# Two row strips of the TensorE array for the two score products, expert slots in four pieces, and a combine's gathers between masks

## The chip, the cores and the metric

The kernel runs on one core of a Trainium2 chip. The metric is the device time of one execution in microseconds. TensorE (PE) multiplies and transposes into PSUM, VectorE (DVE), ScalarE (ACT) and GpSimd (POOL) do the rest, and SP issues most DMAs. Each engine works through its own instructions in order; semaphores tie them together.

## The reference

One block of a transformer with adaptive norms over x of shape (16, 512, 256), all in f32:

```python
h = _layernorm(x, axis=-1) * (1 + ca) + sa
x = x + ga * _L0_attn_ref(h, L0_attn_w_qkv, L0_attn_w_proj, L0_attn_b_proj)   # 16 heads of 16, rope, causal
h = _layernorm(x, axis=-1) * (1 + cb) + sb
x = x + gb * _L0_ffn_ref(h, ...)     # 16 experts, 2 of 4 groups, the best 4 of them per token
return x
```

An expert is `(silu(h @ w_gate.T) * (h @ w_up.T)) @ w_down.T` with 128 inner channels, weighted by the router's score.

## The kernel before

The 16 batches run one after the other. Each has an **attention** of eight head pairs and a **tail**.

*Scores.* A head's q and k are stacked in 64 rows (a high part, the rest below it, and the row maximum). `QT` holds two heads one above the other, [128, 8 pairs, 512]. `KT` has a plane for each of the 16 heads in which the other head's 64 rows are zero, so that a matmul over all 128 rows gives one head's scores; a memset clears it once. Two products are made of each head. An **S fill** (`fill_s`, L546) makes scores by query tile in one of two banks of `ps_s`, adds the causal mask with a bf16 matmul (L549), and DVE takes the row maxima (`row_max`, L1181, L1184). The seventh fill of a pair transposes the maxima (L542), and DVE adds them to `QT` (L1207). A **T fill** (`fill_t`, L561) makes transposed scores with the maxima inside, in one of two banks of `ps_t`; ACT takes the exp (L941) into `probs`, POOL zeroes the upper triangle (L1688, L1691), and `values` (L583) multiplies with V, with four heads in four groups of 32 columns of the array. S fills run two pairs ahead of T fills, so pairs 6 and 7 make none; those of pairs 0 and 1 of the next batch stand at the end of a tail. There are three T fills and three S fills per head. The order of all this is written out by hand in `attention` and `tail` of each engine.

*Experts.* Four batches form a part. Their tokens are scattered by POOL into `sorted_x` (L1711, 16 indirect DMAs per batch, four before the masks of each of pairs 0 to 3 of the next batch). While a later part is in attention, the sorted rows pass through the experts in 40 **slots** (duos) per part, two tiles of 128 rows each. On PE a slot is `slot_a` (`a_transposes` of the slot before, L619; `gate_up`, L611, which first reads the offsets of both tiles' weights from SBUF into registers, L606) and `slot_b` (`x_transposes` of the next, L595; `down` of the one before, L628). ACT does tanh and the copies (L931, L955), DVE `gate` and `up` (L1215, L1222). `PAIR_ORDER` and `TAIL_ORDER` place ten slots per batch: six in pairs 1, 3, 6, 6, 7, 7 and four in the tail (five and five in the first batch of a part). Batches 0 to 3 have none. The last part's 40 slots run alone, behind batch 15.

*Combine.* In batches 8 to 15 the results of batches 0 to 7 are put together, in four token tiles each: four indirect gathers (L1727), `weigh` on DVE (L1230, L1233), `add_stream` on POOL (L1738, L1741), a load and a store on SP. Tiles 0 and 1 are gathered behind the masks of pairs 4 and 5, tiles 2 and 3 in the tail. What is left (batches 8 to 15) is combined beside and behind the last slots.

*Tail.* Output transposes (L767), qkv of the next batch (L737, L740), rope, `stack` transposes (L756) with their copies to `QT` and `KT` on ACT (`stack_out`; a KT bank takes two copies of 64 rows), projection (L785), residual and norm (L1255, L1260), `h2_transposes` (L794), router (L801) and its many small steps on DVE (`route`), and S fills. Half slots stand at `tail_unit(2u)` and `tail_unit(2u+1)` for tail slot u.

Of the kernel before, what the change touches and what calls it, by code (L numbers as in the profile page):

```python
# [9 lines left out]
F32 = mybir.dt.float32  # L10
# [6 lines left out]
P = 128  # L17
# [17 lines left out]
S_FILLS = 7  # L35
# [33 lines left out]
TAIL_ORDER = (5, 1, 3, 7, 0, 4, 2, 6)  # L69
# [78 lines left out]
def build(nc, x, wqkv, wproj, bproj, rw, rbias, wex, ct, wmod, cosq, sinq, tril_bias, ident, zeros, iota, tile_no, region,  # L148
# [5 lines left out]
    with ExitStack() as ctx:  # L154
# [39 lines left out]
        KT = sb("KT", [P, HEADS, SEQ], F32R)  # L194
# [179 lines left out]
        def _(sp):  # L374
# [98 lines left out]
            def batch(b):  # L473
# [17 lines left out]
                for p in range(PAIRS):  # L491
                    if b in COMBINE and p in (4, 5):
                        load_residual(COMBINE[b], p - 4)
                    for q in PAIR_SLOTS.get((b, p), []):
                        slot(q)
                for u in range(TAIL_SLOTS):
                    if b in COMBINE and u in (0, 2):
                        store_out(COMBINE[b], u // 2)
                        load_residual(COMBINE[b], 2 + u // 2)
                    if (b, u) in TAIL_SLOT:  # L500
                        slot(TAIL_SLOT[b, u])
                if b in COMBINE:
                    store_out(COMBINE[b], 2)
                    store_out(COMBINE[b], 3)
# [26 lines left out]
        def _(pe):  # L531
            mm = nc.tensor.matmul

            def fill_s(b, p, k):

                f = s_at(p, k)
                wait(pe, s_used, b, f - 1)
                bank = ps_s[:, f % 2, :]
                if k == S_FILLS - 1:
                    pe.wait_ge(m_ready.sem, m_ready.at(b, p + 1))  # L540
                    for t in range(TILES):
                        ins = nc.tensor.transpose(bank[:, t * P:(t + 1) * P], mt[:, t, :], idn[:])  # L542
                else:
                    h = 2 * p + 1 - k // 3
                    for qt, at, n in (((3, 0, SEQ),), ((2, 0, 3 * P),), ((0, 0, 2 * P), (1, 2 * P, 2 * P)))[k % 3]:
                        mm(bank[:, at:at + n], QT[:, p, qt * P:(qt + 1) * P],  # L546
                           KT[:, h, 0:n], start=True, stop=False, skip_group_check=True)
                    for lo, hi, n in (((3 * P, SEQ, P),), ((2 * P, 3 * P, P),), ((0, 2 * P, 2 * P), (3 * P, SEQ, P)))[k % 3]:
                        ins = mm(bank[:, lo:hi], idn_h[:], mask_h[:, 0:n], start=False, stop=True, skip_group_check=True)  # L549
                ins.then_inc(s_filled.sem, 1)  # L550

            def fill_t(b, h, k):

                f = h * T_FILLS + k
                if k == 0 and h % 2 == 0:
                    pe.wait_ge(s_used.sem, s_used.at(b, s_at(h // 2, S_FILLS - 1) + 1))
                wait(pe, exp_done, b, f - 1)
                bank = ps_t[:, f % 2, :]
                p = h // 2
                for kt, at, q0 in (((0, 0, 0),), ((3, 2 * P, 2 * P), (1, 0, P)), ((2, 0, 2 * P),))[k]:  # L560
                    ins = mm(bank[:, at:at + SEQ - q0], KT[:, h, kt * P:(kt + 1) * P],  # L561
                             QT[:, p, q0:SEQ], start=True, stop=True)
                ins.then_inc(t_filled.sem, 1)
# [36 lines left out]
            def gate_up(q):  # L600

                k = DUO_PART[q]
                if q == 0:
                    pe.wait_ge(experts_in.sem, 64)
                i = q - FIRST_DUO[k]
                offsets[q] = [pe.value_load(table_i[0:1, k % 2, 0:1, 2 * i + j:2 * i + j + 1].rearrange("p a n -> p (a n)"),  # L606
                                            min_val=0, max_val=(EXPERTS - 1) * EXPERT_W) for j in range(2)]
                pe.wait_ge(ht_ready.sem, q + 1)
                for j in range(2):
                    for c in range(KC):  # L610
                        ins = mm(ps_m[q % 2][:, j * GATE_UP:(j + 1) * GATE_UP], hT[:, q % 2, KC * j + c, :],  # L611
# [1260 lines left out]
```

## Time and profile before

| | us |
|---|---|
| median of 3 runs | 2581.77 (2580.98 to 2583.71) |
| profiled execution, whole | 2578.72 |
| its span | 2576.6 |
| PE busy | 1992.1 (77%) |
| DVE busy | 1429.2 (55%) |
| ACT busy | 1078.1 (42%) |
| POOL busy | 936.9 (36%) |
| granted TensorE clock, mean | 0.90 of full |

The profiled execution is 2.1 us longer than its span. Busy shares are means over stages with different limits, so a stage's own windows tell more. A busy PE is not one at its peak, as matmuls overlap. "Issue" is time in which an engine waits for nothing that the profile shows, here mostly for its own sequencer. Starts are us from the span's start.

### The profile page before, as it was taken

Reading aid. Unit: us, or ns where it says so; the run is one execution under the profiler, and the core shown is the slowest. Engines: PE = TensorE matmul, PEld = TensorE weight load, DVE = VectorE, ACT = ScalarE, POOL = GpSimd, SP = SyncE. Lnnn points to the kernel's source line nnn. Section 1 sums busy time; section 2 is a strip of 40 time slices with the busy share of each in tenths; the row PEclk is TensorE's granted clock in tenths of the full one; section 3 lists DMA queues with packets and bytes.
Section 4 is the critical chain, followed back from the end, with each engine's and each line's share of the span. In section 5 each row is a group of like instructions: output and inputs, shape, how many; then the busy total and the mean of one; then the engine's idle time right before and its main releaser. Section 6 shows DMA issues by size and latency. Waiting matters only on the chain. (4 is left out here: it accounts for less than half of the span.)

```text
span 2576.6 us, 37494 instructions
## 1 busy us (share of the span) xinstructions
PE 1992.1 (77%) x11408; PEld 1421.3 (55%) x11408; DVE 1429.2 (55%) x3538; ACT 1078.1 (42%) x2164; POOL 936.9 (36%) x1307
## 2 busy tenths in 40 slices
PE   5878787778887978888888879788887878467710
PEld 3554555546666665656666666656665655355500
DVE  3655657574646555475647565574747575523322
ACT  3334444434444444535444445435444444133300
POOL 2114233231222313144343434353343435434467
PEclk9889798979999999989998999889998999789965
DMA  4010101121212212143322222142322223355533
GB/s 182 1 42 33 41 28 55 34 70 62 91 50 78 70 56 73 37 135 93 101 90 93 83 94 89 56 140 86 109 83 94 85 88 97 110 156 178 179 118 115
DMA packets 172240, 223.86 MB, mean 87 GB/s; under 512 B 21872, under 2 KB 151552, under 8 KB 170512
## 3 DMA queue, kind: packets, MB, share of 16 engines
q1 hardware_dynamic: 147472, 154.33, 18.9%
q0 software_dynamic: 24576, 67.14, 8.1%
q8 instruction: 100, 1.64, 0.3%
q14 instruction: 92, 0.75, 0.1%
HBM read 129.03 MB, written 100.75 MB: 89 GB/s over the span
## 5 line engine op out<-in xcount | busy, mean ns | idle before, releaser
L941 ACT ACTIVATE probs<-ps_t 128x512 f32<-128x512 f32 (+1 forms) x768 | 395.6, 526 | 557.4 <-PE ps_t L561 554.9
L546 PE MATMUL ps_s<-KT,QT 128*128 128x256 f32 (+2 forms) x1024 | 380.4, 418 | 136.9 <-DVE mmax L1184 59.7
L561 PE MATMUL ps_t<-QT,KT 128*128 128x256 f32 (+2 forms) x1024 | 380.4, 421 | 25.4 <-ACT probs L941 25.3
L611 PE MATMUL ps_m<-w_exp,hT 128*128 x1280 | 327.3, 400 | 79.7 <-issue 76.7
L1711 POOL DMA_INDIRECT sorted_x<-h_tok,place_u x256 | 251.0, 981 | 356.5 <-DVE place_u L1473 285.2
L1184 DVE TENSOR_REDUCE mmax<-ps_s 128x1 f32<-128x512 f32 (+1 forms) x512 | 313.7, 618 | 67.6 <-PE ps_s L549 66.7
L1688 POOL TENSOR_SCALAR_AFFINE_SELECT probs<-probs 128x384 f32<-128x384 f32 x256 | 135.2, 528 | 575.6 <-ACT probs L941 575.0
L546 PEld LDWEIGHTS ps_s<-KT,QT 128*128 128x128 f32 x1024 | 203.6, 215 | 234.7 <-DVE mmax L1184 84.5
L611 PEld LDWEIGHTS ps_m<-w_exp,hT 128*128 128x128 f32 x1280 | 238.1, 196 | 136.7 <-issue 108.6
L1215 DVE SCALAR_TENSOR_TENSOR gt<-gt,ps_m 128x256 f32<-128x256 f32 x160 | 66.9, 418 | 395.2 <-ACT gt L955 395.2
L1727 POOL DMA_INDIRECT yg<-sorted_y,row_y x256 | 251.2, 981 | 90.6 <-issue 65.2
L1181 DVE TENSOR_REDUCE mmax<-ps_s 128x2 f32<-128x512 f32 x256 | 176.5, 690 | 120.0 <-PE ps_s L549 120.0
L561 PEld LDWEIGHTS ps_t<-QT,KT 128*128 128x128 f32 x1024 | 198.3, 210 | 70.6 <-issue 53.2
L549 PE MATMUL ps_s<-mask_h,idn_h 128*128 128x128 bf16 (+1 forms) x1024 | 226.9, 265 | 0.0
L1696 POOL TENSOR_TENSOR work<-work 128x512 f32<-128x512 f32 x64 | 87.0, 1359 | 341.6 <-DVE work L1336 341.6
L955 ACT ACTIVATE gt<-ps_m 128x256 f32<-128x256 f32 x160 | 61.4, 384 | 296.1 <-PE ps_m L611 295.8
L756 PE MATMUL ps_t<-idn,OT 128*128 128x128 f32 x1024 | 157.6, 305 | 27.2 <-ACT OT L1047 11.6
L628 PE MATMUL ps_y<-w_exp,aT 128*128 x640 | 167.0, 384 | 2.2 <-ACT aT L931 2.2
L756 PEld LDWEIGHTS ps_t<-idn,OT 128*128 128x128 f32 x1024 | 136.3, 159 | 44.4 <-issue 21.3
L583 PE MATMUL ps_o<-probs,V 128*17 128x512 f32 (+3 forms) x2048 | 159.6, 435 | 0.7 <-POOL probs L1691 0.7
L931 ACT ACTIVATE KT<-ps_t 64x512 fp32r<-64x512 f32 x256 | 151.0, 590 | 15.2 <-PE ps_t L756 12.1
L549 PEld LDWEIGHTS ps_s<-mask_h,idn_h 128*128 128x128 bf16 x1024 | 87.1, 107 | 108.8 <-issue 73.3
(174 smaller groups left out, 3049.9 us busy)
## 6 DMA issues: line engine op xcount, KB each, us to landing
xs<-sorted_x SPq DMA_DIRECT2D x320, 128.0 KB, 2.0
sorted_y<-ye SPq DMA_DIRECT2D x160, 256.0 KB, 2.1
x_in<-x SPq DMA_DIRECT2D x16, 512.0 KB, 4.4
x<-x SPq DMA_DIRECT2D x16, 512.0 KB, 3.9
x_dram<-x SPq DMA_DIRECT2D x16, 512.0 KB, 5.3
sorted_x<-zeros SPq DMA_DIRECT2D x64, 128.0 KB
xc<-x_dram SPq DMA_DIRECT2D x64, 128.0 KB, 2.2
y<-xc SPq DMA_DIRECT2D x64, 128.0 KB, 2.0
```

The source lines that it names most:

```text
L546: mm(bank[:, at:at + n], QT[:, p, qt * P:(qt + 1) * P], KT[:, h, 0:n], start=True, stop=False, skip_group_check=True)
L549: ins = mm(bank[:, lo:hi], idn_h[:], mask_h[:, 0:n], start=False, stop=True, skip_group_check=True)
L561: ins = mm(bank[:, at:at + SEQ - q0], KT[:, h, kt * P:(kt + 1) * P], QT[:, p, q0:SEQ], start=True, stop=True)
L583: ins = mm(ps_o[r0:r0 + HD + 1, kt * P:SEQ], V[:, kt, h, :], probs[:, h % PROB_BUFS, KT_AT[kt]:KT_AT[kt] + n], start=kt == 0, stop=kt == T ...
L611: ins = mm(ps_m[q % 2][:, j * GATE_UP:(j + 1) * GATE_UP], hT[:, q % 2, KC * j + c, :], w_exp[:, bass.ds(offsets[q][j] + c * GATE_UP, GATE_ ...
L628: ins = mm(ps_y[:, j * DIM:(j + 1) * DIM], aT[:, q % 2, j, :], w_exp[:, bass.ds(offsets[q][j] + KC * GATE_UP, DIM)], start=True, stop=True)
L756: ins = nc.tensor.transpose(bank[:, j * P:(j + 1) * P], src[:, 2 * p:2 * p + 2, :].rearrange("p h r -> p (h r)"), idn[:])
L941: nc.scalar.activation(probs[:, h % PROB_BUFS, at:at + n], ps_t[:, f % 2, 0:n], ACT.Exp, scale=SCALE)\
L1181: ins = nc.vector.tensor_reduce(mmax[:, h, 0:2], ps_s[:, f % 2, :].rearrange("p (t n) -> p t n", t=2), AX_X, ALU.max)
L1184: ins = nc.vector.tensor_reduce(mmax[:, h, qt:qt + 1], ps_s[:, f % 2, 0:(qt + 1) * P], AX_X, ALU.max)
L1711: po.indirect_dma_start(out=sorted_x[k % 2][:, :], out_offset=bass.IndirectOffsetOnAxis(ap=place_u[:, t, j:j + 1], axis=0), in_=h2_tok[:, ...
L1727: po.indirect_dma_start(out=yg[:, n % 2, j, :], out_offset=None, in_=sorted_y[k % 2][:, :], in_offset=bass.IndirectOffsetOnAxis(ap=row_y[: ...
```

## The change

- `KT` becomes [128, 8 pairs, 512]: two heads one above the other, as in `QT`. The memset goes, and a bank of `ps_t` goes to `KT` in one copy instead of two.
- T and S matmuls use 64 rows, the strip of their head. `fill_both` issues a T fill and an S fill together, T of one strip and S of the other, block by block, then the masks over 128 rows. The seventh fill is `max_rows`. The S fills of k = 1 and 2 change places.
- A slot on PE is made of four pieces, and `gate_up` reads one tile's offset, multiplies it, and then does the other tile. In pairs the pieces lie between the steps; the orders of ACT and DVE follow.
- Tail slot 5 becomes tail slot 4, whose `gate_up` stands before h2's transposes.
- Combine: gathers of tiles 0 to 3 in pairs 4 to 7, two before each mask; scatters likewise two by two. `add_stream` of tiles 0 and 1 opens pairs 6 and 7; `weigh` of tiles 0 to 2 closes pairs 5 to 7 and that of tile 3 follows `o_token`; stores and loads of SP move along.

```diff
-TAIL_ORDER = (5, 1, 3, 7, 0, 4, 2, 6)
+TAIL_ORDER = (4, 1, 3, 7, 0, 5, 2, 6)
-        KT = sb("KT", [P, HEADS, SEQ], F32R)
+        KT = sb("KT", [P, PAIRS, SEQ], F32R)
...
+            def fill_both(b, t_fill, s_fill):
+                t_blocks, s_blocks = (), ()
+                if t_fill is not None:
+                    h, k = t_fill
+                    f = h * T_FILLS + k
+                    if k == 0 and h % 2 == 0:
+                        pe.wait_ge(s_used.sem, s_used.at(b, s_at(h // 2, S_FILLS - 1) + 1))
+                    wait(pe, exp_done, b, f - 1)
+                    t_bank, t_rows, t_pair = ps_t[:, f % 2, :], strip(h), h // 2
+                    t_blocks = (((0, 0, 0),), ((3, 2 * P, 2 * P), (1, 0, P)), ((2, 0, 2 * P),))[k]
+                if s_fill is not None:
+                    p, k = s_fill
+                    f = s_at(p, k)
+                    wait(pe, s_used, b, f - 1)
+                    s_bank, s_rows = ps_s[:, f % 2, :], strip(2 * p + 1 - k // 3)
+                    s_blocks = (((3, 0, SEQ),), ((0, 0, 2 * P), (1, 2 * P, 2 * P)), ((2, 0, 3 * P),))[k % 3]
+                for i in range(max(len(t_blocks), len(s_blocks))):
...
+                        t_last = mm(t_bank[:, at:at + SEQ - q0], KT[t_rows, t_pair, kt * P:(kt + 1) * P],
+                                    QT[t_rows, t_pair, q0:SEQ], start=True, stop=True)
...
+                        mm(s_bank[:, at:at + n], QT[s_rows, p, qt * P:(qt + 1) * P], KT[s_rows, p, 0:n],
+                           start=True, stop=False, skip_group_check=True)
+                if s_fill is not None:
...
+                        ins = mm(s_bank[:, lo:hi], idn_h[:], mask_h[:, 0:n], start=False, stop=True, skip_group_check=True)
...
-            def gate_up(q):
+            def gate_up(q, j):
...
-                offsets[q] = [pe.value_load(table_i[0:1, k % 2, 0:1, 2 * i + j:2 * i + j + 1].rearrange("p a n -> p (a n)"),
-                                            min_val=0, max_val=(EXPERTS - 1) * EXPERT_W) for j in range(2)]
+                at = table_i[0:1, k % 2, 0:1, 2 * i + j:2 * i + j + 1].rearrange("p a n -> p (a n)")
+                offsets[q, j] = pe.value_load(at, min_val=0, max_val=(EXPERTS - 1) * EXPERT_W)
...
+            def slot_piece(q, i):
+                if i == 0:
+                    if not first_duo(q):
+                        a_transposes(q - 1)
+                    gate_up(q, 0)
+                elif i == 1:
+                    gate_up(q, 1)
+                elif i == 2:
+                    if not last_duo(q):
+                        x_transposes(q + 1)
+                elif not first_duo(q):
                     down(q - 1)
...
+                    def step(h, k):
+                        fill_both(b, (h, k), (p + 2, T_FILLS * (h % 2) + k) if ahead else None)
+
+                    step(h0, 0)
                     if slots:
-                        slot_a(slots[0])
-                    fill_t(b, h0, 1)
+                        slot_piece(slots[0], 0)
                     if p + 1 < PAIRS:
-                        fill_s(b, p + 1, 6)
+                        max_rows(b, p + 1)
+                    step(h0, 1)
+                    if slots:
+                        slot_piece(slots[0], 1)
                     if len(slots) == 2:
                         slot_b(slots[0])
...
-                        for i in range(2):
-                            strip = slice(STRIP * i, STRIP * (i + 1))
-                            ins = copy(KT[strip, 2 * at + i:2 * at + 8:2, t * P:(t + 1) * P], src[strip])
-                        ins.then_inc(stack_ready.sem, 1)
+                    copy((QT, KT)[k // 2][:, at:at + 4, t * P:(t + 1) * P], src).then_inc(stack_ready.sem, 1)
...
-                    if b in COMBINE and p >= 6:
-                        weigh(COMBINE[b], p - 6)
+                    if b in COMBINE and p >= 5:
+                        weigh(COMBINE[b], p - 5)
...
                 for p in range(PAIRS):
-                    if b and p < TILES:
-                        scatter(b - 1, p)
-                    mask_probs(b, 2 * p)
-                    mask_probs(b, 2 * p + 1)
...
+                    c = COMBINE.get(b)
+                    if c is not None and p >= 6:
+                        add_stream(c, p - 6)
+                    for i in range(2):
+                        if b and p < TILES:
+                            scatter(b - 1, p, (2 * i, 2 * i + 1))
+                        if c is not None and p >= TILES:
+                            gather(c, p - TILES, (2 * i, 2 * i + 1))
+                        mask_probs(b, 2 * p + i)
```

## Rows read from the trace of the kernel before

**Rows 1.** Stretches: pairs of batches 2 and 10; us, busy PE, PEld, DVE, ACT, POOL

```profile
314.70:320.60 5.90, 5.15 (x30) 3.36 (x30) 5.08 (x10) 3.19 (x7) 4.81 (x7) 1.00 0.19 67
...
1402.10:1411.90 9.80, 8.42 (x48) 6.23 (x48) 5.81 (x13) 4.77 (x11) 5.57 (x9) 1.00 0.18 63
...
1445.70:1459.00 13.30, 11.61 (x82) 8.18 (x80) 5.91 (x16) 6.84 (x17) 6.48 (x10) 1.00 0.27 80
1459.00:1467.00 8.00, 7.97 (x48) 7.31 (x49) 2.04 (x5) 6.34 (x16) 0.77 (x2) 1.00 0.42 131
```

**Rows 2.** Stretches: the tail of batch 10, and the last 40 slots

```profile
1466.60:1536.70 70.10, 54.96 (x317) 41.26 (x315) 46.20 (x129) 31.01 (x63) 26.69 (x30) 0.95 0.27 82
2263.70:2460.70 197.00, 152.46 (x720) 113.32 (x720) 61.15 (x144) 75.47 (x160) 77.13 (x88) 0.98 0.54 167
```

**Rows 3.** Chain of waits, then PE's timeline, in the last slots: start, us

```profile
2319.89 2.00 PE ps_m L611 x8
2323.70 1.14 issue
...
2323.27 0.44 PE L619 MATMUL ps_m<-idn,gt 128*128 128x128 f32 x2
2324.85 0.48 PE L611 MATMUL ps_m<-w_exp,hT 128*128 x1 [1.14 <-issue]
```

**Rows 4.** Timeline of PE in pair 4 of batch 10, T and S fills

```profile
1435.38 0.56 PE L561 MATMUL ps_t<-QT,KT 128*128 128x256 f32 x2
...
1436.17 0.36 PE L561 MATMUL ps_t<-QT,KT 128*128 128x256 f32 x1
1436.72 0.47 PE L561 MATMUL ps_t<-QT,KT 128*128 128x512 f32 x1 [0.19 <-ACT probs L941]
1437.03 0.40 PE L546 MATMUL ps_s<-KT,QT 128*128 128x512 f32 x1
1437.27 0.23 PE L549 MATMUL ps_s<-mask_h,idn_h 128*128 128x128 bf16 x1
1437.31 0.54 PE L561 MATMUL ps_t<-QT,KT 128*128 128x256 f32 x2
```

**Rows 5.** The same timeline around `values`, and a line of the weight loads

```profile
1431.95 1.70 PE L583 MATMUL ps_o<-probs,V 128*17 128x512 f32 x16
1433.58 0.50 PE L546 MATMUL ps_s<-KT,QT 128*128 128x512 f32 x1
...
1434.45 0.23 PE L549 MATMUL ps_s<-mask_h,idn_h 128*128 128x128 bf16 x1
1434.61 0.84 PE L583 MATMUL ps_o<-probs,V 128*17 128x256 f32 x16
...
1432.40 0.12 PEld L583 LDWEIGHTS ps_o<-probs,V 128*17 128x17 f32 x4 [0.31 <-issue]
```

**Rows 6.** Offset reads of L606; waits in batch 10's attention: us, times, longest

```profile
L606 PEldq TENSOR_LOAD <-table_i x320: 294/298/543, 582.7 to 2453.8; - x160
...
PE ps_m L611 <- issue: 2.7, 5, 0.7
```

**Rows 7.** Forms of ACT's copy line L931, min/median/max ns

```profile
L931 ACT ACTIVATE KT<-ps_t x256: 578/592/595, 40.9 to 2096.9; 64x512 fp32r<-64x512 f32 x128
...
L931 ACT ACTIVATE QT<-ps_t x128: 592/597/619, 39.5 to 2093.3; 128x512 fp32r<-128x512 f32 x128
```

**Rows 8.** Timelines of PE and DVE in the tail of batch 10

```profile
1489.66 1.56 PE L785 MATMUL ps_o<-w_proj,probs 128*128 128x256 f32 x6 [2.18 <-ACT probs L931]
...
1506.93 1.11 PE L794 MATMUL ps_o<-idn,h_tok 128*128 128x128 f32 x4 [5.11 <-DVE h_tok L1260]
...
1520.63 0.49 PE L546 MATMUL ps_s<-KT,QT 128*128 128x512 f32 x1 [2.11 <-ACT KT L931]
...
1502.56 2.60 DVE L1255 SCALAR_TENSOR_TENSOR h_tok<-x,mv,shifts 128x256 f32<-128x256 f32 x4
1505.20 1.67 DVE L1260 SCALAR_TENSOR_TENSOR h_tok<-h_tok,rstd,shifts 128x256 f32<-128x256 f32 x4
...
1515.48 1.53 DVE L1233 SCALAR_TENSOR_TENSOR yg<-yg,w_tok 128x256 f32<-128x256 f32 x3
```

More of the change, by code:

```diff
@@ L34 @@
 S_FILLS = 7
-S_FILLS = 7
 T_FILLS = 3
@@ L552, in fill_t, with strip @@
[L552 to L563, printed above, removed]
+            def strip(h):
+                return slice(STRIP * (h % 2), STRIP * (h % 2 + 1))
@@ L705, in attention @@
                         h1_transposes(b + 1)
-                    fill_t(b, h1, 0)
-                    if ahead:
-                        fill_s(b, p + 2, 4)
+                    step(h1, 0)
                     if p and p % 2 == 0:
@@ L998, in attention @@
                     exps(b, 2 * p, 0)
+                    if slots and not first_duo(slots[0]):
+                        a_out(slots[0] - 1)
+                    exps(b, 2 * p, 1)
                     if slots:
-                        slot_a(slots[0])
-                    exps(b, 2 * p, 1)
+                        tanh(slots[0])
                     if len(slots) == 2:
@@ L1009, in attention @@
                         h1_out(b + 1, 1)
+                    if p and p % 2 == 0:
+                        o_out(b, p // 2 - 1)
                     if len(slots) == 2:
-                        slot_a(slots[1])
-                    elif slots:
-                        slot_b(slots[0])
+                        if not first_duo(slots[1]):
+                            a_out(slots[1] - 1)
+                    elif slots and not last_duo(slots[0]):
+                        x_out(slots[0] + 1)
                     exps(b, 2 * p + 1, 1)
+                    if len(slots) == 2:
+                        tanh(slots[1])
+                    elif slots and not first_duo(slots[0]):
+                        y_out(slots[0] - 1)
                     exps(b, 2 * p + 1, 2)
@@ L1287, in attention @@
                         maxima_in(b, p + 1)
+                    if ahead:
+                        row_max(b, p + 2, 1)
+                        row_max(b, p + 2, 2)
                     if slots:
@@ L1294, in attention @@
                     if ahead:
-                        for k in (2, 3, 4):
-                            row_max(b, p + 2, k)
-                    if len(slots) == 2:
-                        gate(slots[1])
-                    if ahead:
+                        row_max(b, p + 2, 4)
                         row_max(b, p + 2, 5)
@@ L1546, in tail @@
                 o_token(b, 3)
+                if b in COMBINE:
+                    weigh(COMBINE[b], 3)
                 units(2)
@@ L1709, in scatter @@
                     po.wait_ge(xt_done.sem, FIRST_DUO[k - 1])
-                for j in range(TOP_K):
+                for j in js:
                     po.indirect_dma_start(out=sorted_x[k % 2][:, :],
@@ L1713, in scatter, with gather @@
                                           in_=h2_tok[:, t, :], in_offset=None).then_inc(scattered.sem, 16)
-            def gather(c, t):
+            def gather(c, t, js=range(TOP_K)):
                 n, k = combine_no(c, t), PART_OF[c]
@@ L1724, in gather @@
                     po.wait_ge(ye_stored[1].sem, ye_stored[1].at(end // 2, 0))
-                for j in range(TOP_K):
+                for j in js:
                     i = tile_in_part(c, t)
```

129 lines of the change are left out of this document (50 added, 79 removed).

## The prediction

> **What bounds the kernel now.** I read the stretches first. The span of 2576.6 us has three kinds of stage: sixteen batches (an attention of eight head pairs and a tail each; batches 4 to 15 also carry expert slots), a loop of the last 40 slots, and the last gathers. Four pairs of batches 2 and 10 [rows 1] show who sets a pair. Without a slot (314.7) DVE is busy 5.08 of 5.90 us and PE 5.15: both are near their end. With one slot (1402.1) PE has 8.42 of 9.80 and DVE only 5.81. Pairs 6 and 7 (1445.7, 1459.0) make no more S fills: PE is busy 11.61 of 13.30 and 7.97 of 8.00. So attention with slots is PE's. The tail (1466.6, 70.1 us) is nobody's by its mean [rows 2], PE 54.96 and DVE 46.20; there single waits decide, read from the timeline of the engines. In the last slot loop (197 us for 40 slots) the chain of waits steps from the gate and up matmuls to an "issue" piece of about 1 us and back [rows 3].
>
> **Strips in attention.** Today a T or S matmul uses 128 rows, half of them the zeros of KT. Afterwards T sits in one strip of 64 rows and S in the other, so that both can stream at once; the masks still use all 128 rows. The timeline of PE at the full clock [rows 4] gives today's step k=0: T512 starts at 1436.72, S512 at 1437.03, the mask at 1437.27, the next T at 1437.31, so 0.59 us. Its columns, 512+512+128 at 2.4 GHz, are 0.48; the rest, 0.11, are gaps. Step k=1 (1435.38 to 1436.17) is 0.79 for 1536 columns (0.64), gaps 0.15. For k=2 I estimate 768 columns, 0.32, and 0.11. If the strips overlap wholly, 640, 1024 and 512 columns are left: 0.21, 0.21 and 0.11 us saved, 0.53 per head.
>
> Against it: each step now goes from the full array to strips and back. The trace has no row strips; the nearest rows are the `values` matmuls, which use groups of 32 columns [rows 5]. A mask at 1434.45 streams 128 columns (0.05), and `values` starts 0.16 behind it: 0.11 to enter. The `values` from 1431.95 have 2x1024+2x768 cycles, 1.49 us, but the S512 behind them starts after 1.63 and lasts 0.50 where the same form lasts 0.40 in a stream [rows 4]: about 0.24 to leave, with a weight load that nothing covers. I take 0.30 for the two switches of a step in place of gaps of 0.11 to 0.15, so +0.53 per head: the overlap is paid back whole. The bounds are 0 (row strips don't drain) and 0.35 per step. I take the switch, as the only rows with a tiled array show it both ways, and +0.1 per head for a little overlap that fails. Six pairs with S fills: +1.2 us per batch, of which DVE's share of the pair hides a third: +0.8.
>
> The Trainium skill ("TensorEngine Tiling (Array Packing)", Tiling Modes) says that changing the tiling mode, not just the tile, drains the engine. By that rule the switch price stands for row strips too, and the sum stays as above; [rows 5] agree for column groups, and no row here shows it for row strips.
>
> Pairs 6 and 7 have no S to overlap, and each of 12 T steps becomes a switch pair amid full-array work; three of the 24 boundaries face `values` and switch already. 21 times about 0.12 is +2.5 us in batches 4 to 15, where PE is full. In batches 0 to 3 these pairs have slack: +1.0.
>
> **Slots cut in four.** `gate_up` read both weight offsets before its first matmul; now one, and the second behind the four mm's of j=0. A read is a load of 0.29 to 0.54 us [rows 6] and register work; from the transposes at 2323.27 to the matmuls at 2324.85 there are 1.58 us for two, 0.79 each [rows 3], with the transposes beside the first. In one attention PE idles 2.7 us before L611 for "issue" alone [rows 6]. With one read, and in pairs a whole T/S step ahead of the second, I take back 2.3 per batch with slots. Bounds 0 (a read waits for the matmuls in flight) and 2.7. The finer pieces also feed DVE's row maxima more evenly; I count that at nothing, as DVE isn't the bound there, and if it should starve it costs some tenths per pair.
> In the last loop a period holds 2.00 of matmuls and an issue piece of 1.14 (0.85 to 1.19 over the loop) [rows 3]. The first read remains; the second lies under 0.9 us of j=0 matmuls but starts only once these are dispatched, so a hole of some 0.15 is left: 0.55 saved, 40 slots, **-22 us** (bounds 0 and -32). It is on the path: tanh, gate, up and the next transposes follow it. The gathers at the end then start so much earlier; their own 116 us stay.
>
> **The tail.** (a) KT copies: four of 592 ns become two of 597 per token tile [rows 7]. Twice this ends a wait of PE: project waits 2.18 us for an ACT copy that is queued behind four of them, and the first S fill waits 2.11 us for the last four [rows 8]. A third time they stand ahead of round_qk and of the exp that starts route. So 1.2 is won on the way to h2, and 1.2 again before route, in each tail: **-2.4**. (b) In batches 8 to 15 `weigh` leaves DVE ahead of h2 and ahead of route (1.53 us for its last three steps at 1515.48 [rows 8], some 1.9 with the first). The first stands in part beside POOL's power, which h2 awaits anyway; but POOL's gate multiply and add, which it sets off, lie beside h2's first four writes, 2.60 us where the next four take 1.67 [rows 8]. I take -1.0 and -1.8, and give back 1.0 where a chain is then held by another engine. (c) Tail slot 5 becomes slot 4: its transposes and gate_up (0.44 and 2.00 [rows 3]) lie in the 5.11 us in which PE waits for h_tok [rows 8], and they and a gate and up on DVE leave the stretch behind logits, where DVE is full up to the next attention. Its second half now stands between the two h2 transposes (with two copies of 0.6 on ACT [rows 7]), which costs 1.2. Together I take -0.1 in batches 4 to 15. Tails: 4x2.4 + 4x2.5 + 8x(2.4+1.8+0.1) = **-54 us**. Against it 12 S fills in each tail switch alone, +0.2 each; DVE's maxima, which PE awaits there, hide most: +0.7 per tail, **+11**.
>
> **POOL and SP.** Gathers 2 and 3 and an add leave the tail; pairs 4 to 7 now hold four gathers each, as pairs 0 to 3 hold four scatters. Such a pair costs POOL 5.57 us busy (1402.1 [rows 1]), an estimated 6.8 with the issue time between its nine pieces, and pairs 6 and 7 have an add too. Pairs 4 to 7 are 7.9 to 13.3 us long. Queued behind each gather pair is a mask, and behind that `values`. Nothing on PE should wait, since the last mask comes behind a pair of 8 us and `qkv` covers it. `weigh` of tile 0 moves into pair 5 on DVE; behind it stand the row additions of pair 6, which has room. SP's stores and residual loads stand behind the slots of pairs 6 and 7, so no slot waits for them. The zeroing of KT at the start lies under the loads: 0.
>
> **The sum.** Batches 4 to 15: 12x(0.8+2.5-2.3) = +12. Batches 0 to 3: 4x(0.8+1.0) = +7. Tails -54+11. Last loop -22. Total -46 on the profiled execution's 2578.7 us; the median is 3 above it, so 2581.8-46, about 2535 us.
>
> **The rivals.** (1) *Strips overlap and switches are free.* For: four weight loads of `values` in four groups take 0.12 us together [rows 5]. Then four pairs of batches 4 to 15 win 1.06 each, pairs 0 and 5 about 0.5, DVE being next: 5.2 instead of +0.8, and the 2.5 goes: 8.5x12 = 102. Batches 0 to 3 win 5.5x4 = 22, the S fills of the tails 11. 2535-135 = 2400. The Trainium skill ("TensorE: Matmul & The Clock Gate", Measured speedup vs the span model) has four row tiles at 3.07 times the rate of one; that is this rival's overlap, and no run here shows it yet. Chance 0.24.
> (2) *Weight loads of the two strips go one after the other*: +0.10 in each of 36 steps, 16 batches, 58, less 12 that DVE hides: 2581. Chance 0.13.
> (3) *The slower side: strips don't overlap at all, yet switch.* Then the 0.53 per head isn't saved: 1.06 per pair, 6 pairs, 16 batches, 102, less 7 in slack: 2630. It decides from the point where a step costs 0.08 more than I took (46 over 576 steps). Against it: two groups of `values` do overlap. Chance 0.14.
> (4) *POOL falls behind in pairs 4 to 7*, so that `values` of the last heads waits for masks: 2.5 us (two gathers) in each of 8 batches, 2555. Chance 0.09.
> The forecast itself has 0.40.
>
> **The numbers.** A measurement of this kernel can tell about 0.2%, 5 us, from no change. Faster: 0.39 of the forecast, all of (1), 0.04 of (2), 0.08 of (4): 0.75. Within 0.2%: 0.05. Slower: 0.20. For 8 in 10 the range takes in part of (1) and most of (3): 2410 to 2620.
>
> **What would show it.** In the timeline, T and S starting a few ns apart with the mask at once behind them (1), or about 0.1 later with a weight load of its own (forecast), or T and S a full stream apart (3). PE's idle time for "issue" before L611 should be half. The last loop should take 175 us. PE's 5.1 us wait for h_tok should shrink below 1, and each tail fall from 70 to about 66. A pair without slot should stay near 5.9. If the tails don't shrink, or the clock granted in pairs falls, the forecast is wrong even where the strips do as told.

## The result, and the profile after

| | before | after |
|---|---|---|
| median, us | 2580.98 | 2562.04 (2551.18 to 2569.07, 5 runs) |
| ratio to before | | 0.9926, 95% interval 0.9908 to 0.9945 |
| profiled execution, its span | 2578.72, 2576.6 | 2569.07, 2567.0 |
| PE busy | 1992.1 | 2139.5 |
| granted TensorE clock, mean | 0.90 | 0.83 |

The kernel is 0.74% faster: 19 us where 46 were forecast. The profiled execution of after is the longest of its five, so its span shows only 9.6 of the 19. Both traces are cut at the same instructions: the first exp of each attention, its last exp, the last `place_u` copy, the last `down`. The row at half clock adds up the time in which the granted clock is 0.5 of full, 1.2 GHz of 2.4.

| us, sums over the trace | before | after | change | forecast |
|---|---|---|---|---|
| start | 76.5 | 67.5 | -9.0 | 0 |
| attention, batches 0 to 3 | 217.5 | 253.8 | +36.3 | +7 |
| attention, batches 4 to 15 | 853.0 | 902.1 | +49.1 | +12 |
| tails, batches 0 to 3 | 245.5 | 241.5 | -4.0 | |
| tails, batches 4 to 7 | 282.8 | 264.9 | -17.9 | |
| tails, batches 8 to 15 | 558.4 | 506.5 | -51.9 | all tails: -43 |
| last loop | 226.4 | 213.9 | -12.5 | -22 |
| last gathers | 116.6 | 116.9 | +0.3 | 0 |
| half clock | 520 | 866 | +346 | |

Everything but attention gave 95 us; attention took 85 of them back. The added time at half clock lies in attention too: 106 us there before, 453 after. The page of after: PE's busy time, the granted clock in 40 slices, and the costliest lines (out<-in, count | busy, mean ns of one | idle before, its releaser).

```profile
PE 2139.5 (83%) x11408; PEld 1343.4 (52%) x11408; DVE 1415.4 (55%) x3538; ACT 1010.9 (39%) x2036; POOL 925.5 (36%) x1306
PEclk8676777778889898979889898969888898879955
L568 PE MATMUL ps_t<-QT,KT 64*128 64x256 f32 (+2 forms) x1024 | 432.4, 469 | 68.6 <-DVE mmax L1208 43.6
L626 PE MATMUL ps_m<-w_exp,hT 128*128 x1280 | 357.5, 416 | 13.2 <-issue 11.3
```

The clock row shows only 6 and 7 in slices 2 to 9, roughly batches 0 to 3. Each slice is 64 us, so tails are in it; before, two of these eight stood at 7 and the others at 8 or 9. L568, the T matmul, has a releaser it did not have: DVE's row maxima, 43.6 us. And the "issue" idle before gate and up is 11.3 us in place of 76.7: it fell by much more than the half that was forecast.

Stretches of after: us, busy PE, PEld, DVE, ACT, POOL, clock, DMA share, GB/s. First pairs 0, 1 and 3 of batch 2, then pairs 1, 2, 3, 5 and 6 of batch 10, its tail, and the last 40 slots [rows 1, 2].

```profile
316.97:324.47 7.50, 7.33 (x29) 3.61 (x29) 4.95 (x9) 3.16 (x7) 3.25 (x6) 0.50 0.05 17
324.47:332.05 7.58, 7.32 (x29) 3.61 (x29) 5.00 (x10) 3.15 (x6) 5.40 (x9) 0.50 0.19 69
...
341.84:347.38 5.54, 4.69 (x29) 2.51 (x29) 4.79 (x10) 3.16 (x6) 3.99 (x7) 1.00 0.13 47
...
1421.06:1429.73 8.67, 8.67 (x48) 5.70 (x47) 5.20 (x11) 4.83 (x10) 4.92 (x8) 0.88 0.18 62
1429.73:1437.99 8.26, 6.93 (x62) 3.17 (x61) 5.34 (x11) 3.54 (x7) 5.89 (x9) 1.00 0.43 143
1437.99:1445.78 7.79, 7.79 (x47) 4.98 (x47) 5.19 (x11) 4.72 (x11) 4.97 (x8) 1.00 0.16 53
...
1454.03:1463.02 8.99, 6.62 (x28) 3.18 (x29) 6.66 (x19) 3.16 (x7) 5.86 (x9) 0.68 0.14 40
1463.02:1479.57 16.55, 16.55 (x82) 10.59 (x83) 7.97 (x18) 7.29 (x16) 7.87 (x13) 0.76 0.26 76
...
1488.82:1553.60 64.78, 57.94 (x319) 41.51 (x317) 44.51 (x127) 25.44 (x54) 13.50 (x16) 0.92 0.23 73
...
2263.70:2460.00 196.30, 154.53 (x720) 111.26 (x720) 61.18 (x144) 75.17 (x160) 84.38 (x96) 0.93 0.59 176
```

Pair 1 of batch 2 has the work of pair 3, yet takes 7.58 us at 0.50 with PE busy for 7.32, where pair 3 takes 5.54 at 1.00 with PE busy for 4.69. Before, that pair 1 stood at 1.00 and took 5.90 [rows 1]. A pair with a slot at full clock fell from 9.80 to 7.79. Pair 6 rose from 13.30 at 1.00 to 16.55 at 0.76, and PE is busy in all of it.

PE's timeline of after in pair 3 and pair 5 of batch 10 (start, us, in brackets the idle time before and its releaser) [rows 4]:

```profile
1441.45 0.38 PE L568 MATMUL ps_t<-QT,KT 64*128 64x256 f32 x1
1441.45 0.44 PE L574 MATMUL ps_s<-KT,QT 64*128 64x384 f32 x1
1441.83 0.23 PE L578 MATMUL ps_s<-mask_h,idn_h 128*128 128x128 bf16 x1
1441.99 0.50 PE L568 MATMUL ps_t<-QT,KT 64*128 64x512 f32 x1
1441.99 0.50 PE L574 MATMUL ps_s<-KT,QT 64*128 64x512 f32 x1
1442.42 0.23 PE L578 MATMUL ps_s<-mask_h,idn_h 128*128 128x128 bf16 x1
...
1454.50 0.63 PE L541 MATMUL ps_s<-idn,mt 128*128 128x128 f32 x4 [0.32 <-DVE mt L1224]
1457.14 0.38 PE L568 MATMUL ps_t<-QT,KT 64*128 64x256 f32 x1 [2.01 <-DVE mmax L1208]
```

T and S start together: the strips overlap. The mask comes 0.43 behind them and the next pair of matmuls 0.16 behind the mask. From mask to mask the step is 0.59, the figure of before. Less the 0.21 and 0.05 us that 512 and 128 columns take at 2.4 GHz, 0.22 and 0.11 are left for the two switches, 0.33 where I had taken 0.30. So the step price was right. The second part of the fence is the wait that I did not price. That T could have gone ahead is shown by the runs in which it does, below. Here T stands 2.01 us behind S's wait for DVE, which does the next batch's norm first:

```profile
1454.28 1.39 DVE L1291 BATCH_NORM_STATS2 stats<-x_in 128x6 f32<-128x256 f32 x4
1455.81 0.38 DVE L1295 BATCH_NORM_AGGREGATE mv<-stats 128x2 f32<-128x6 f32 x4
...
1456.31 0.68 DVE L1208 TENSOR_REDUCE mmax<-ps_s 128x1 f32<-128x512 f32 x1
```

In this trace the clock falls to 0.5 at 1457.3, right behind that wait, and stays there until 1471.0, into pair 6.

PE's timeline in the tail of batch 10 [rows 8], where the waits of 2.18, 5.11 and 2.11 us have become 0.72, 1.65 and 0.69:

```profile
1510.03 1.99 PE L808 MATMUL ps_o<-w_proj,probs 128*128 128x256 f32 x8 [0.72 <-ACT probs L954]
...
1525.78 0.66 PE L817 MATMUL ps_o<-idn,h_tok 128*128 128x128 f32 x4 [1.65 <-DVE h_tok L1284]
...
1537.03 0.49 PE L574 MATMUL ps_s<-KT,QT 64*128 64x512 f32 x1 [0.69 <-ACT KT L954]
```

Waits of PE (2263 to 2460 us), then of SP (2290 to 2440 us), in the last loop of after (us in total, times, longest):

```profile
PE ps_m L611 <- DMA xs<-sorted_x: 11.2, 12, 2.5
PE ps_m L626 <- issue: 11.0, 27, 0.8
...
SPq L461 <- DMA y<-xc: 19.9, 10, 2.7
```

PE now waits 11.2 us for token rows to arrive. SP issues those loads late, as it stands 19.9 us at stores of the combine. Before, SP's wait was 14.1 in the same stretch, and PE waited for no rows there, only 38.4 us for "issue" where it is 11.0 now. The 40 slots take 196.3 us where 175 were forecast.

The start. One DVE instruction (ns min/median/max, first and last start), first before, then after:

```profile
L1620 DVE TENSOR_SCALAR probs<-probs x1: 5158/5158/5158, 11.1 to 11.1; 128x32 f32<-128x32 f32 x1
```
```profile
L1642 DVE TENSOR_SCALAR probs<-probs x1: 182/182/182, 11.5 to 11.5; 128x32 f32<-128x32 f32 x1
```

It took 5.16 us while POOL was zeroing KT, and 0.18 without. The run with an early memset, below, shows that the memset lay on the path.

### The profile page after: what moved, and what is told of

Its sections match the earlier page's. It is cut to its first block and busy times, and to the rows that moved or that the text cites. A ratio compares the mean times of both kernels' runs of the same rounds, so it can differ in the third digit from the quotient of the medians.

```text
span 2567.0 us, 37907 instructions
## 1 busy us (share of the span) xinstructions
PE 2139.5 (83%) x11408; PEld 1343.4 (52%) x11408; DVE 1415.4 (55%) x3538; ACT 1010.9 (39%) x2036; POOL 925.5 (36%) x1306
## 5 line engine op out<-in xcount | busy, mean ns | idle before, releaser
L574 PE MATMUL ps_s<-KT,QT 64*128 64x256 f32 (+2 forms) x1024 | 463.2, 497 | 35.8 <-DVE mmax L1208 19.2
L568 PE MATMUL ps_t<-QT,KT 64*128 64x256 f32 (+2 forms) x1024 | 432.4, 469 | 68.6 <-DVE mmax L1208 43.6
L626 PE MATMUL ps_m<-w_exp,hT 128*128 x1280 | 357.5, 416 | 13.2 <-issue 11.3
L568 PEld LDWEIGHTS ps_t<-QT,KT 64*128 64x128 f32 x1024 | 205.0, 223 | 262.7 <-issue 207.4
L574 PEld LDWEIGHTS ps_s<-KT,QT 64*128 64x128 f32 x1024 | 215.6, 234 | 77.3 <-DVE mmax L1208 37.4
L578 PE MATMUL ps_s<-mask_h,idn_h 128*128 128x128 bf16 (+1 forms) x1024 | 237.3, 278 | 0.0
L599 PE MATMUL ps_o<-probs,V 128*17 128x512 f32 (+3 forms) x2048 | 184.2, 487 | 0.0
L644 PE MATMUL ps_y<-w_exp,aT 128*128 x640 | 175.6, 399 | 2.2 <-ACT aT L954 2.2
L541 PE MATMUL ps_s<-idn,mt 128*128 128x128 f32 x512 | 106.0, 345 | 33.3 <-DVE mt L1224 31.2
```

Of the source, the lines that this page charges most:

```text
L568: t_last = mm(t_bank[:, at:at + SEQ - q0], KT[t_rows, t_pair, kt * P:(kt + 1) * P], QT[t_rows, t_pair, q0:SEQ], start=True, stop=True)
L574: mm(s_bank[:, at:at + n], QT[s_rows, p, qt * P:(qt + 1) * P], KT[s_rows, p, 0:n], start=True, stop=False, skip_group_check=True)
L578: ins = mm(s_bank[:, lo:hi], idn_h[:], mask_h[:, 0:n], start=False, stop=True, skip_group_check=True)
L599: ins = mm(ps_o[r0:r0 + HD + 1, kt * P:SEQ], V[:, kt, h, :], probs[:, h % PROB_BUFS, KT_AT[kt]:KT_AT[kt] + n], start=kt == 0, stop=kt == T ...
L644: ins = mm(ps_y[:, j * DIM:(j + 1) * DIM], aT[:, q % 2, j, :], w_exp[:, bass.ds(offsets[q, j] + KC * GATE_UP, DIM)], start=True, stop=True)
```

## The experiments

All times are medians, each ratio is to the kernel before on the same chip (2581.4, 2584.9, 2582.9 and 2583.0 us in the four sets), and stage sums are cut as in the table above. They come from one profiled execution each, which can lie some 10 us off its median: the one of full rows is 11.6 below, the one of after 7.0 above. The edits are shown shortened. The theory: the loss in attention is the granted clock under strips. Rivals: the switches between strips and full array; the joint step's order; the slot pieces.

**Full rows.** The changed kernel with KT zero-padded again and T and S over 128 rows.

```diff
-t_rows = strip(h);  s_rows = strip(2 * p + 1 - k // 3);  KT one plane per pair, one copy
+t_rows = s_rows = slice(0, P);  KT one plane per head, zeroed, two copies
```

> The changed kernel with its whole order, but T and S matmuls over all 128 rows again: KT with zero halves, its memset and two copies per bank. Clock theory (strips leave the array so little streaming that the chip grants 1.2 GHz for long stretches): mean granted clock back from 0.83 to 0.90 or more, attention of batches 0 to 3 back from 63 us to about 54, total near 2510 us although copies (+20) and memset (+9) return. Switch theory (the time went into draining between strips and the full array, the clock only follows): the clock stays near 0.83, only the lone T steps of pairs 6 and 7 win, total near 2550.

2519.29 us, 0.9771 [0.9755, 0.9787]: strips cost 43 us. Attention falls by 121 us (32.5 and 88.7) and its half-clock time from 453 to 145; the tails grow by 55 and the start by 9. The mean clock is 0.88, below the 0.90 expected. Of the 128 pairs, 53 are at full clock in both traces and make 17 us of the 121; the other 75 make 104. Of the 17, 15 are in pair 7, where T steps stand alone between slot pieces, 1.2 us in each. How a strip step behind full-array work loses is to be seen in PE's timeline of full rows, then of after, in pair 3:

```profile
1408.85 1.08 PE L646 MATMUL ps_y<-w_exp,aT 128*128 x4
1409.58 0.47 PE L570 MATMUL ps_t<-QT,KT 128*128 128x256 f32 x1
1409.89 0.33 PE L576 MATMUL ps_s<-KT,QT 128*128 128x384 f32 x1
1410.07 0.23 PE L580 MATMUL ps_s<-mask_h,idn_h 128*128 128x128 bf16 x1
```
```profile
1443.69 1.08 PE L644 MATMUL ps_y<-w_exp,aT 128*128 x4
1444.71 0.38 PE L568 MATMUL ps_t<-QT,KT 64*128 64x256 f32 x1
...
1445.08 0.23 PE L578 MATMUL ps_s<-mask_h,idn_h 128*128 128x128 bf16 x1
```

From `down` to the mask it is 1.22 us in full rows and 1.39 in strips: a strip step behind full-array work enters 0.29 later than a full one and its overlap brings back only 0.12.

**Strips only where T and S go together**, full rows elsewhere.

```diff
+both = t_fill is not None and s_fill is not None
+rows_of = strip if both else lambda h: slice(0, P)
```

> As the kernel with full rows, but steps that have both a T and an S fill use the two strips; lone T and lone S fills use 128 rows. Clock theory: pairs 0 to 2 of batches 0 to 3 stay at half clock as in the changed kernel, attention there about 62 us, total near 2570, above full rows. Switch theory: this keeps what pays and drops what doesn't, so it is the fastest of the three, near 2520.

2597.37 us, 1.0062 [1.0046, 1.0079], 78 us above full rows. The switch theory had it as the fastest of the three; it is the slowest. Of the 121 us that strips cost attention, 57 are gone here, nearly all in pairs 6 and 7 (36 and 18), whose T steps stand alone; the other 64 belong to the joint steps. Against full rows, the 57 pairs at full clock in both traces are 4 us shorter, the other 71 are 68 us longer: at full clock the joint strips cost nothing. Pair 1 of batch 2 takes the same time as in after, again at 0.50:

```profile
335.10:342.68 7.58, 7.32 (x29) 3.60 (x29) 4.99 (x10) 3.15 (x6) 5.40 (x9) 0.50 0.19 69
```

**Strips alone.** The kernel before with 64-row matmuls, a KT of pairs, one copy and no memset; order and slots as before.

```diff
-KT[:, h, kt * P:(kt + 1) * P], QT[:, p, q0:SEQ]
+KT[strip(h), p, kt * P:(kt + 1) * P], QT[strip(h), p, q0:SEQ]
```

> The kernel before with nothing changed but the strips: KT without zero halves, one copy per bank, no memset, T and S matmuls of 64 rows in the old order; slots, tail and combine as before. Clock theory: mean clock near 0.83, attention of batches 0 to 3 near 63 us; total 2581 + 86 for attention - 9 memset - 20 copies, about 2640. Switch theory, as on record: +19 for attention, + 11 tail fills, -29: about 2580.

2753.27 us, 1.0668 [1.065, 1.0686]: 172 us slower. Attention grows from 1070 to 1286, half-clock time to 1053 us. PE's timeline there:

```profile
346.23 0.46 PE L564 MATMUL ps_t<-QT,KT 64*128 64x512 f32 x1 [0.20 <-ACT probs L944]
346.23 0.49 PE L549 MATMUL ps_s<-KT,QT 64*128 64x512 f32 x1
...
1536.94 0.49 PE L564 MATMUL ps_t<-QT,KT 64*128 64x512 f32 x1
1537.29 0.44 PE L549 MATMUL ps_s<-KT,QT 64*128 64x384 f32 x1
...
1537.28 0.18 PEld L549 LDWEIGHTS ps_s<-KT,QT 64*128 64x128 f32 x1 [0.16 <-DVE mmax L1178]
```

A T fill and an S fill issued one behind the other mostly overlap here too: behind 164 of the 192 T matmuls of 512 columns S starts within 20 ns. In the other 28 it is late, and in the 27 where it is 0.26 to 0.35 us late it waited for DVE's row maxima. Against the kernel before, the 25 pairs at full clock in both traces are 13 us longer, the other 103 are 203 us longer. Its tails fall by 30 us, 1.9 each: the single KT copy (and the lone S steps) by themselves.

**Fillers.** The changed kernel with two unread matmuls of 256 bf16 columns behind each T and S step, in batches 0 to 3. This is added work.

```diff
+for _ in range(2):
+    mm(ps_y[:, 0:2 * P], idn_h[:], mask_h[:], start=True, stop=True)
```

> The changed kernel with extra matmuls that nobody reads: two bf16 matmuls of 256 columns into ps_y behind each step with T and S in batches 0 to 3 (72 per batch). Clock theory: the granted clock of those attentions rises from 0.69 to over 0.9 and they get shorter, 63 to about 57 us, in spite of more work; total 20 us under the changed kernel. Switch theory, or a clock that doesn't follow PE's streaming: 72 x 0.11 to 0.21 us more per attention, 8 to 15 us each, total 30 to 60 us above.

2565.23 us, 0.9925 [0.99, 0.9951]: nothing lost, but not the 20 us of gain expected either; the attention of batches 0 to 3 takes 251 us in place of 254. Pair 1 of batch 2 with fillers, to be held against 7.58 at 0.50, and the same pair of batch 1:

```profile
323.33:329.34 6.01, 5.73 (x42) 3.01 (x42) 4.98 (x10) 3.15 (x6) 5.02 (x9) 1.00 0.19 68
...
199.06:208.57 9.51, 9.51 (x42) 4.75 (x42) 4.95 (x9) 3.15 (x6) 5.42 (x8) 0.50 0.16 57
```

The same 42 matmuls take 6.01 us at 1.00 and 9.51 at 0.50. So the clock alone makes 3.5 us of such a pair. The fillers lift it in three of the four batches (1.00, 0.50, 1.00 and 0.89 in pair 1), not in each.

**More fillers**: four, behind every T step of batches 0 to 3.

```diff
-for _ in range(2):
+for _ in range(4):
```

> The changed kernel with four bf16 matmuls of 256 columns, that nobody reads, behind every T or T and S step of batches 0 to 3 (192 per batch). Clock theory: those attentions run wholly at 2.4 GHz, pairs 0 and 1 at about 6.3 us instead of 7.5, though PE streams 0.43 us more per step; whole attention 60 us, total within 10 us of the changed kernel. If the clock doesn't follow PE's streaming: 192 x 0.16 = 30 us more per attention, total 2680.

2572.3 us, 0.9961 [0.9944, 0.9977]. Pair 0 of batch 2 becomes 12.07 us, still at 0.51; pair 1 is full of PE work and shorter than after's, and stands at 1.00 in all four batches:

```profile
331.37:338.25 6.88, 6.88 (x54) 4.24 (x54) 4.86 (x8) 3.16 (x7) 4.79 (x8) 1.00 0.17 60
```

More work on PE, less time in the pair, because the clock is up. That ties pair 1's time to the granted clock, and the clock to what PE does. As a remedy it fails: the fillers win 2.0 us in pairs 1, 2 and 4 of batch 2 and lose more in the others, and the attention of the four batches grows by 18 us.

**Split offset reads alone.** The kernel before; `gate_up` reads tile 1's offset behind tile 0's four matmuls.

```diff
-offsets[q] = [pe.value_load(...) for j in range(2)]
+for j in range(2):  offset = pe.value_load(...);  four matmuls of tile j
```

> The kernel before with one edit: gate_up reads the offset of the second tile behind the matmuls of the first. As on record: 0.55 us per slot in the last loop, less what SP's waits take back (the changed kernel won 12.5 there), so -12 us; in attention and tails up to 2.3 us per batch with slots, -28 at most. Total 2545. If a read waits for matmuls in flight, no change, 2581.

2521.11 us, 0.9751 [0.9735, 0.9768]: 64 us of gain from this one edit, more than any other part that was run alone. In the traces it is 57: attention of batches 4 to 15 falls by 33 us, the last loop by 15, the tails by 7. A pair with one slot (9.80 before, [rows 1]):

```profile
1380.51:1389.63 9.12, 8.20 (x47) 6.12 (x46) 5.78 (x13) 4.75 (x10) 5.54 (x9) 1.00 0.18 66
```

**Full rows with the old combine**: gathers, scatters, `weigh`, `add_stream` and SP's stores and loads where they were before.

```diff
-if b in COMBINE and p >= 5:  weigh(COMBINE[b], p - 5)
+if b in COMBINE and p >= 6:  weigh(COMBINE[b], p - 6)
```

> Full rows as in e1 with the combine put back as before: gathers behind the masks of pairs 4 and 5 and in the tail, weigh and the adds in their old places. On record for the move: 1.8 us per tail of batches 8 to 15, 14 us in all, so 2533. Rival: moving it only shifts the load into attention (pair 5 lost 1.1 us to DVE) and is worth under 5 us.

2539.36 us, 0.9822 [0.9806, 0.9839]: against full rows the new combine is worth 20 us by the medians, 13 by the ratios. In the traces it takes 24 from the tails of batches 8 to 15, 3.0 each, and costs 7 in the attention of batches 4 to 15.

**Full rows, memset first, loads later.** KT's memset opens POOL's program; in the last loop SP issues the combine's residual load one slot behind its store.

```diff
+po.memset(KT[:].bitcast(F32), 0.0)      # first on POOL
-if i in LEFT_AT:  store and load
+if i in LEFT_AT:  store
+if i - 1 in LEFT_AT:  load
```

> Full rows as in e1, with KT zeroed ahead of everything else on POOL, and in the last loop SP's load of a left tile one slot behind the store that frees its buffer. If the memset's cost at the start was DVE's slowed write beside it (5.16 us against 0.18), the first exp comes at 71.5 instead of 76.2 us; if the copies alone made the start, it stays at 76. If SP's wait for the stores starves the x loads in the last loop, that stage falls from 210 to about 200 us; if PE's reads are the bound, it stays. Total 2519 - 15 = 2504.

2512.74 us, 0.9715 [0.9698, 0.9731]: the start falls from 76.2 to 70.7, the last loop from 210.2 to 205.1. The 128x32 write on DVE takes 0.18 us again, as POOL is done with KT at 7.8 us. PE's wait for token rows in the last loop falls from 9.4 to 0.8 us. Of after's 9.0 us at the start, some 5.5 are thus the memset's place; the rest would be the KT copies in the opening chain, which no run shows alone.

**T ahead of the wait for the S bank**, in full rows (all else as the last). All T matmuls of a step now come before its S matmuls.

```diff
-wait(pe, s_used, b, f - 1)
 T matmuls
+wait(pe, s_used, b, f - 1)
 S matmuls, masks
```

> The changed kernel with full rows, the early memset and the last loop's residual loads one slot later (as e5_full_early, 2512.7 us), and one edit more: the joint step issues its T matmuls before it waits for the S bank, and S follows. Theory A (joining T and S couples T to DVE's row maxima: with full rows pair 2 of a batch with slots takes 8.5 us where the kernel before takes 7.9): pairs 2 and 4 go back to 7.9, some 1.1 us in each of 12 batches, total near 2500. Theory B (the coupling costs nothing, since the T matmuls that get ahead have exps that wait anyhow): 2513 within 4 us. Which of the two holds also says how much of the 3 to 4 us of added pair time at full clock strips have to earn back.

2454.09 us, 0.9489 [0.9465, 0.9514]: 59 us, over four times the 13 that I had expected. Batch 10's waits of PE, before this edit (first fence) and with it:

```profile
PE ps_t L572 <- DVE mmax L1218: 2.0, 1, 2.0
```
```profile
PE ps_s L579 <- DVE mmax L1219: 1.6, 1, 1.6
```

The wait is nearly as long, but T and the exps behind it no longer stand in it. Of 50 us in attention, 16 lie in the 97 pairs that are at full clock in both traces, 34 in the others, which are pairs 0 and 5 almost alone.

**The same edit in the changed kernel**, with strips.

> The changed kernel, strips and all (2562.0 us), with one edit: the joint step issues its T matmuls before it waits for the S bank, and the S matmuls follow. In full rows the same edit took 2512.7 to 2454.1. Theory A (the attention's loss is the coupling of T to DVE's row maxima: in the changed kernel T waits for them at the head of pair 5 for 2.0 us, and PE falls to 1.2 GHz behind it): the same 50 to 60 us come back with strips, 2505 to 2512, and the half-clock time falls from 866 us towards 600. Theory B (the loss is the strips' own effect on the granted clock, which the coupling has no part in): half-clock time stays above 800 us and the total stays within 15 us of 2562. Between the two, the coupling and the strips each hold a part: about 2530.

2542.96 us, 0.9845 [0.981, 0.9879]: 19 us come back, the half-clock time is 810 us. Stretches of pairs 1 and 2 of batch 10:

```profile
1412.93:1422.13 9.20, 9.20 (x47) 6.07 (x47) 5.37 (x11) 4.83 (x11) 5.12 (x8) 0.82 0.16 57
1422.13:1430.03 7.90, 6.93 (x60) 3.29 (x59) 5.05 (x10) 3.52 (x7) 5.65 (x9) 1.00 0.46 151
```

Pair 2 goes from 8.26 to 7.90, as in full rows; pair 1 stays on a low clock. So the added wait holds 19 of the 85 us that attention lost. Held against the kernel before, attention is still 66 us longer: the 56 pairs at full clock in both traces are 7 us shorter, the other 72 are 74 us longer. That fits the theory of the clock.

**The tail slot.** `TAIL_ORDER` as before, first in full rows, then in the changed kernel.

```diff
-TAIL_ORDER = (4, 1, 3, 7, 0, 5, 2, 6)
+TAIL_ORDER = (5, 1, 3, 7, 0, 4, 2, 6)
```

> The full-row kernel of e1_full_rows (2519.3 us) with one part undone: tail slot 5 stays first in the tail in place of slot 4, so no gate_up stands ahead of h2's transposes. The prediction priced this move at -0.1 us per batch with slots: then 2520. Rival: gate_up in PE's 5.1 us wait for h_tok is worth its 2.0 us of matmuls less the 1.2 that its second half costs between the h2 transposes, 0.8 us in 12 tails and up to 2.0: 2529 to 2543, and the wait for h_tok comes back to about 5 us in each tail.

> The changed kernel with tail slot 5 first in the tail again, in place of slot 4. The same edit in full rows took 2519.3 to 2502.2, the tails of batches 8 to 15 to 530.6 from 538.2 and the half-clock time to 540 us from 612, where the prediction had priced the move at nothing. If that is a property of the tail: 2545 with strips too, the gain in tails. If it was drift between sets of runs: 2562.

Full rows: 2502.16 us, 0.9691 [0.9671, 0.9711], 17 us faster with the old slot. Strips: 2586.68 us, 1.0009 [0.9996, 1.0022], 25 us slower with it. In both, PE's wait for h_tok returns from 35 to 59 us over the run. The tail of batch 10: full rows with slot 4, full rows with slot 5, strips with slot 5 (after, above, is strips with slot 4).

```profile
1447.97:1517.35 69.38, 57.77 (x316) 42.79 (x314) 44.96 (x127) 30.66 (x62) 14.53 (x17) 0.87 0.23 72
```
```profile
1448.41:1515.12 66.71, 54.18 (x316) 40.71 (x314) 44.59 (x126) 30.64 (x61) 14.43 (x17) 0.96 0.24 76
```
```profile
1497.14:1562.56 65.42, 56.84 (x319) 41.37 (x317) 44.53 (x127) 25.54 (x54) 13.51 (x16) 0.94 0.23 71
```

In full rows the slot in the gap comes with a tail at 0.87 where it is 0.96 without. In strips the tail stands above 0.9 either way, and there the filled gap counts: 1.0 us a tail, and as much again in attention. Why the clock falls in the one and not in the other is open.

**Old pairs, the rest new.** Pairs, KT and rows as before; split reads, new combine, tail slot 4 first, early memset, later loads.

```diff
 fill_t, fill_s, KT and the pairs' order as before
+split reads; combine, TAIL_ORDER, memset and loads as in the kernels above
```

> Pairs and KT in 128 rows in the order of the kernel before, with the rest of the change: one offset read behind the other, the new combine, tail slot 4 first, and the early memset and later residual loads. The kernel before with the split reads alone took 2521.1. If parts add: less about 24 us of combine in the tails of batches 8 to 15 plus 7 in their pairs (from 2539.4 against 2519.3 with full rows), less 5 at the start and 5 in the last loop: 2521 - 17 - 10 = 2494, and what the tail slot brings comes on top. Rival: the parts don't add, as the combine's gain in the full-row kernel came from its own pair order; then about 2511, no better than e5_full_early.

2506.01 us, 0.9709 [0.9693, 0.9725]: the parts do not add. The tails of batches 8 to 15 fell by 9 us against the split reads alone, not 24, and the half-clock time rose from 532 to 607. The joint order with T ahead of the wait (2454.09) beats this one by 52.

**The best of all**: full rows, T ahead of the wait, split reads, new combine, early memset, later loads, tail slot 5 first.

```diff
-TAIL_ORDER = (4, 1, 3, 7, 0, 5, 2, 6)      # as the uncoupled full rows
+TAIL_ORDER = (5, 1, 3, 7, 0, 4, 2, 6)
```

> The version meant to beat both: full rows, joint steps with T ahead of the wait for the S bank, split offset reads, the new combine, the early memset, the later residual loads (all as e9_full_uncoupled, 2454.1) and tail slot 5 first as in the kernel before. If the slot's 17 us add to it: 2437. If the move's loss was only the half-clock stretches that e9 has already lost: 2450 to 2454.

2445.58 us, 0.9468 [0.9452, 0.9484]: 5.3% below the kernel before and 4.5% below the changed one. The slot adds 8.5 us, half of what it did without the edit at the wait, though the four runs without it spread over 22 us. Its half-clock time is 485 us, the lowest of all, and pair 1 of batch 10, with one slot, takes 7.94 us at full clock:

```profile
1341.41:1349.35 7.94, 7.72 (x48) 6.12 (x48) 6.11 (x12) 4.66 (x11) 5.99 (x9) 1.00 0.23 83
```

## Why the prediction was right and wrong

The kernel did become faster and the time lies in the range, but the size is off: -19 us against -46, through one step that was wrong, two that were missed, and gains that were larger than I took them for.

*Strips in attention: wrong.* The price of a step was right at full clock: T and S together, the mask behind a drain, 0.59 as before; "paid back whole" is what the rows show, and pair 7's lone switches cost 1.2 us of the 2.5 that I took for pairs 6 and 7. Rivals (1), (2) and (3) fall with it. For (1) the weight loads and the drain would have had to vanish, for (2) and (3) the step to lengthen. But the sum took every pair at the clock it had before, and this is the step that failed: attention was forecast to lose 19 us and lost 85. The 85 is net of what the split reads save there, 33 us by themselves. With strips attention's time at half clock went from 106 to 453 us; the same order in full rows has 145 and an attention 121 us shorter. Of those 121 us only 17 lie in pairs that are at full clock in both traces. That a lower clock lengthens a pair by itself is shown by the 6.01 and 9.51 us that equal work took at 1.00 and at 0.50. I had named a fall of the clock as what would break the forecast and given it neither price nor chance. A hint was there: in the trace of before, pair 0 of batch 2 stood at 0.71 and pair 5 at 0.64, so a clock that moves was part of this kernel.

The mode switch that the Trainium skill ("TensorEngine Tiling (Array Packing)", Tiling Modes) describes, a drain at each change of mode, agrees with these rows for row strips: the mask starts 0.43 us behind a T512 that streams 0.21, and 0.16 lie between a mask and the next strip matmul. The cost that decided is another.

*The joint step's wait: missed.* The forecast listed a new order, not that T now stands behind DVE's row maxima. In batch 10 it is one wait of 2.01 us; undoing it gave 19 us with strips and 59 in full rows. The step that should have found it is the question of what is queued behind each wait: `fill_both` has the wait for S above the T matmuls, in the diff.

*Slots cut in four: right in kind.* Forecast -28 in attention and -22 in the last loop; the edit alone brought -33, -15, and -7 in tails, where I had counted nothing. The read lies behind the matmuls as said. The loop's term was too large: "issue" fell by 27 us, but PE then waits 11.2 us for rows that SP loads late, and the loop stands at 0.93 of the clock where it was 0.98.

*Tails: right in kind, short in size.* -74 against -43. By the runs: KT's copy 1.9 a tail (forecast 2.4 less 0.7), the combine 3.0 (forecast 1.8), the slot 1.0 (forecast 0.1), the split reads some 0.4. These make 6.3 for batches 8 to 15, and 6.5 were measured. That they meet so well is in part luck, as they come from kernels of different orders, and with the old pairs the parts did not add. The slot was mis-sized most: of PE's wait for h_tok 24 us in 12 tails are gone, 2.0 each, and undoing it cost 1.0 a tail and 1.2 in the attention behind it.

*POOL and SP: right.* `values` (L599) has 0.0 us of idle time before it over the whole run, and where pair 6 is longer, PE is busy 16.55 of 16.55. Rival (4) falls.

*The start: missed.* "Lies under the loads" was argued from the place, not from a row. The row of a 128x32 write that took 5158 ns was in the trace.

What stays open: why strips lower the clock. The fillers show that PE's own work bears on it, as more of it brings pair 1 to 1.00 or near it in three of four batches and, with four per step, in all. But the fillers add both full-array rows and busy time, and no run changes one alone. Open too is the slot's opposite sign in full rows.

## What to carry to other kernels

Before an edit that makes TensorE's matmuls leaner, look at the granted clock of each stretch, and price the edit at both levels. A pair that PE sets took 9.51 us at the lower level and 6.01 at the higher with the same work, and that can outweigh an overlap. When two fills are joined in one step, put each engine wait directly ahead of the matmuls that need it. Register reads on PE's queue belong behind matmuls already queued: here that one move alone was worth three times what the whole change was.

## What the runs showed that I had not expected

Added work shortened a pair: 7.58 to 6.01 us with two more matmuls in each of six steps, the clock going from 0.50 to 1.00. A POOL memset of KT stretched one small DVE write from 0.18 to 5.16 us. Two 64-row matmuls on different row strips start within 20 ns of each other even with a semaphore wait between them, if it is already met; where S started 0.3 us late, it waited for DVE's row maxima. And savings at full clock were a poor guide to the total: the edit at the wait showed 16 us in pairs at full clock and 59 in the time.
